# Another wait for GpSimd's first low part at the entry to the experts

**Profiler page.** One profiled execution on the slowest core, in us unless ns is written; L12 is line 12 of the kernel. 1 busy time (PEld: TensorE's weight loads), 2 busy tenths in 40 slices (PEclk: granted clock), 3 DMA queues, 4 the chain that ended last, 5 costly groups with the idle time before them and its releaser, 6 DMA issues.

```text
span 277.3 us, 5091 instructions; the slowest of 8 cores (275.5 to 277.3 us)
## 1 busy us (share of the span) xinstructions
PE 237.6 (86%) x1612; PEld 206.1 (74%) x1612; DVE 198.0 (71%) x576; ACT 190.5 (69%) x538; POOL 164.5 (59%) x203
## 2 busy tenths in 40 slices
PE   2778988868798899999998763699999989999991
PEld 1355655756687788879886643599999989999991
DVE  0568885798765788898898698387777765555554
ACT  1179886238989999999999864257676556666620
POOL 3068001623669876885567044858888669888822
PEclk9989999999999999999999997579999999999998
DMA  4640920284004999324003001374666554660001
GB/s 106 137 151 0 251 57 0 56 222 103 0 5 116 265 314 302 116 117 77 2 0 64 14 1 40 81 201 128 177 175 174 169 171 132 193 181 11 2 0 38
DMA packets 11291, 30.14 MB, mean 109 GB/s; under 512 B 2561, under 2 KB 4482, under 8 KB 10626
## 3 DMA queue, kind: packets, MB, share of 16 engines
q1 hardware_dynamic: 9280, 19.53, 25.8%
q0 software_dynamic: 1440, 10.03, 13.3%
q10 hardware_dynamic: 546, 0.27, 0.4%
HBM read 31.66 MB, written 0.26 MB: 115 GB/s over the span
## 4 chain that ended last, share of the span: by engine, by line
PE 41%; ACT 27%; DVE 22%; issue 4%; POOL 4%; DMA 1%; POOLq 0%; ACTq 0%; DVEq 0%
PE bank L1587 7%; PE bank L1589 7%; PE bank L1588 7%; ACT sb_b_probs L937 6%; ACT sb_probs L269 4%; ACT sb_normed L910 4%; PE bank L1611 3%; PE bank L1613 3%; PE bank L1612 3%; ACT sb_normed L917 2%; ACT sb_pT_h L276 2%; ACT sb_qTb L927 2%; PE bank L1152 2%; DVE sb_b_st L985 2%; DVE sb_b_magic L646 2%
## 5 line engine op out<-in xcount | busy, mean ns | idle before, releaser
L1328 POOL TENSOR_TENSOR sb_e_wl<-sb_e_raw,sb_e_wh 128x768 fp32r<-128x768 f32 x40 | 74.3, 1866 | 19.4 <-ACT sb_e_wh L1348 17.2
L1587 PE MATMUL bank<-sb_x_h,sb_e_wh 128*128 128x256 f32 x160 | 46.1, 288 | 0.0
L1588 PE MATMUL bank<-sb_x_h,sb_e_wl 128*128 128x256 f32 x160 | 45.7, 286 | 0.0
L1589 PE MATMUL bank<-sb_x_l,sb_e_wh 128*128 128x256 f32 x160 | 45.7, 286 | 0.0
L1388 ACT ACTIVATE sb_e_hid_h<-bank 128x256 fp32r<-128x256 f32 x40 | 15.4, 386 | 31.2 <-DVE bank L1517 23.4
L1348 ACT ACTIVATE sb_e_wh<-sb_e_raw 128x768 fp32r<-128x768 f32 x40 | 33.3, 842 | 0.0
L1587 PEld LDWEIGHTS bank<-sb_x_h,sb_e_wh 128*128 128x128 f32 x160 | 31.4, 196 | 0.0
L1588 PEld LDWEIGHTS bank<-sb_x_h,sb_e_wl 128*128 128x128 f32 x160 | 31.2, 195 | 0.0
L1589 PEld LDWEIGHTS bank<-sb_x_l,sb_e_wh 128*128 128x128 f32 x160 | 31.2, 195 | 0.0
L863 POOL TENSOR_TENSOR sb_b_probs<-sb_b_probs,sb_b_precip 128x256 f32<-128x256 f32 x32 | 21.3, 685 | 10.5 <-DVE sb_b_precip L1012 10.0
L910 ACT ACTIVATE sb_normed<-bank,sb_b_nbias,sb_b_nrstd 128x128 f32<-128x128 f32 x64 | 25.1, 525 | 1.4 <-POOL sb_b_nbias L856 1.4
(11 more groups left out here) (207 smaller groups left out, 682.3 us busy)
## 6 DMA issues: line engine op xcount, KB each, us to landing
sb_e_raw<-w_tiles SPq DMA_DIRECT2D x40, 384.0 KB, 3.8
sb_w<-w_pairs POOLq DMA_DIRECT2D x4, 1536.0 KB, 9.8
sb_wc_raw<-wc_pairs SPq DMA_DIRECT2D x4, 512.0 KB, 5.2
sb_wp<-wproj_pairs POOLq DMA_DIRECT2D x4, 512.0 KB, 8.7
sb_sel<-sel POOLq DMA_DIRECT2D x1, 1536.0 KB, 8.9
sb_xT<-xT SPq DMA_DIRECT2D x1, 256.0 KB, 4.3
sb_w_o<-w_oT SPq DMA_DIRECT2D x1, 256.0 KB, 4.1
sb_xres<-x SPq DMA_DIRECT2D x1, 256.0 KB, 4.6
```

What stands on the lines that cost most here:

```text
L1328: pool.tensor_tensor(w_l[k][:], e.raw[t % RAWS][:], w_h[k][:].bitcast(F32), ALU.subtract).then_inc(w_ready, 1)
L1587: pe.matmul(bank[:, 0:NT], w_h[k][:, col], e.x_h[:, c, :], start=(c == 0), stop=False)
L1588: pe.matmul(bank[:, 0:NT], w_l[k][:, col], e.x_h[:, c, :], start=False, stop=False)
L1589: mm = pe.matmul(bank[:, 0:NT], w_h[k][:, col], e.x_l[:, c, :], start=False, stop=(c == KC - 1))
```

**Timings so far.**

- median of 3 runs: 279.61 us (279.1 to 279.9)
- span of the profiled execution, slowest core: 277.3 us
- spans of all cores: 275.5 to 277.3 us
- TensorE matmul busy: 237.6 us (86%)
- VectorE busy: 198.0 us (71%)
- ScalarE busy: 190.5 us (69%)
- GpSimd busy: 164.5 us (59%)
- 40 low parts of GpSimd: 74.3 us, 1866 ns each

**Computes.**

```
x = layernorm(x + attn(x))
x = layernorm(x + xattn(x, ctx))          # catq = fp8(cat / smooth); out = catq @ wproj.T
# ffn(x):
logits = x @ gate_w.T                     # 32 experts, the 4 best are taken
w = softmax(logits) at the 4 best, scaled to sum 1
large = sum over experts of (silu(x @ Wg) * (x @ Wu) * cw_large) @ Wd    # 32 x 96
small = the same over 16 chunks of 128, with cw_small
x = layernorm(x + large + 0.05 * small)
```

**Patch.** GpSimd waits for `gate_low` instead of the first count of `x_normed` before it makes the low part of tile 0. Nothing else is altered: batch 1's root and the wait for both normed batches follow as before.

```
         norm.root(pool, 0, FIRST)
-        pool.wait_ge(x_normed, 1)
+        pool.wait_ge(gate_low, 1)
         split_low(0)
         for b in range(1, NB):
             norm.root(pool, b, FIRST + b)
         pool.wait_ge(x_normed, NB)
         for t in range(1, TILES):
             split_low(t)
```

**Forecast.** The serial chain led by VectorE at the entry to the experts was taken to set the end; the subtraction's 1.51 us came off whole, 279.61 - 1.51 = 278.10 us, predicted 278.1, range 277.0 to 279.1.

**After the run.** The kernel needs nearly the same time, 0.43% less.

With the change the kernel takes 278.23 us (median of 22 runs, 277.22 to 279.97) against 279.59 us before (22 runs, 278.45 to 280.6). The ratio is 0.9957 with a 95% interval of 0.9946 to 0.9969: 1.2 us less, between 0.9 and 1.5 (the two medians lie 1.36 us apart, the two means 1.2). The profiled execution is the slowest of the 22: 279.97 us, with a span of 278.2 us on its slowest core, core 3.

What follows compares the result with a forecast made beforehand.

Steps and rivals of the forecast that it cites:

- for 1.51 us: Last rounding subtraction of stage B: 1.93 us beside GpSimd's low part of tile 0, 0.42 alone; GpSimd's work costs it 1.51.
- the sum: Whole kernel: the 1.51 us lost by the subtraction is taken off the end, 279.61 - 1.51 = 278.10 us.
- the strongest way to the other side: Entry: moved low part stretches VectorE's float32 output sum and moments, delays batch 1's root; 280.6 us; chance of slower 0.04.
- A reason that held only in part: VectorE beside the moved low part: pieces reading PSUM or in float32 keep their length; such a piece took 0.42 us.
- Two readings of the rows: Entry: subtraction and low part end together; batch 1's root, at 173.90 us before, is ready at 172.39 with the change.
- The step that fell short: End of the entry: turn, logits and first expert product all move up by the whole 1.51 us.
- The clock: Expert tiles: half clock returns to full at 183 us; if at the same moment as before, only about 0.75 gained (278.86).

**Why the prediction was right, and where it fell short.**

Some names first. The entry is the stretch from batch 0's norm on VectorE to the first expert product on TensorE. In it TensorE turns batch 0's normed x and then makes batch 1's eight output products; the last four of them need the result of VectorE's last rounding subtraction of stage B.

**The cause.** The kernel is faster because VectorE's last rounding subtraction of stage B no longer runs beside GpSimd's low part of tile 0. It took 1.93 to 1.95 us before and takes 0.42 or 0.43 with the change, on every core. With the low part moved behind both norms, and so nowhere near the gate weights, the subtraction also took 0.42 us and the kernel 277.73 us against 279.32; with the low part cut in two, the first half where the whole had been, it ended 0.28 us behind GpSimd's first half, as it had ended 0.29 us behind the whole. I had read GpSimd as the one that holds VectorE up, for 1.51 us: that is what the subtraction lost. The whole time fell by less, 1.2 us.

**What else in the sum held.** The low part ran for 1.83 to 1.85 us from the end of the gate weights' low part, VectorE's pieces beside it (low part of x 0.42, output sum 0.48, moments 0.43) kept their length, and the root of batch 1 was not held up where it mattered: on the slowest core GpSimd had been idle for 0.90 us. So what I had named as the strongest way to the other side, stretched float32 pieces and a late root, did not come. A trace of the late root is there: on cores at full clock the low part ends about as the root is wanted, and their best entry is 7.60 us against 7.52 with the low part moved behind the norms.

**A reason that held only in part.** I had written that what reads PSUM or is float32 keeps its length beside GpSimd. The pieces beside the moved low part read PSUM or a single float32 input, and they kept their length. But a float32 subtraction with two inputs in SBUF, later in the kernel, took 2.10 us and ended 0.56 us behind GpSimd's; it never ran without GpSimd, but its end suggests that the type did not protect it. Two readings of the rows were off by less: the subtraction had ended 0.29 us behind the low part and not together with it, and 173.90 us was where batch 1's root began, not where it was ready.

**The step that fell short** is the one by which the whole 1.51 us reach the end of the entry: "turn, logits and first expert product all move up by 1.51 us". From batch 0's norm to the first expert product it was 9.46 us before; with the change it was 8.52 on seven of eight cores, a gain of 0.95 us. With the subtraction short, the turn of x and the eight output products on TensorE end last. At a granted clock of 0.50 (1.2 GHz) they take 2.4 us from the turn's start, at 1.00 (2.4 GHz) 1.4; before, with the subtraction in between, it was 3.3 to 3.4 at either clock. In the kernel before, the turn and the first four products were hidden behind the long subtraction, so I saw only the last four (1.05 us) on the chain and counted the rest as free.

That TensorE is what limits the entry was tested twice. With the low part halved and the subtraction at 1.12 us instead of 0.42, the entry was 8.65 us on the one core whose turn ran at half clock, hardly longer than 8.52. And with 14 unused products on TensorE ahead of the turn, in both kernels, the entries came to lie 2.0 us apart instead of 1.0 (7.03 and 9.06 us), though the measured times of these two differ by 1.05 us only.

A second profile of the changed kernel had five cores at full clock with 7.60 to 7.95 us, 1.5 to 1.9 us off: there turn and products were done after 1.4 to 1.8 us, largely before the clock fell, while in the kernel before the last four products took 1.03 or 1.04 us, at half clock, on all eight cores. Over both profiles of the changed kernel the 16 cores average 8.25 us, 1.2 us below before's 9.47, which agrees with the 1.2 us (0.9 to 1.5) of the ratio.

**The clock** was the right thing to doubt, but in the wrong place. I let it bend the gain through the moment at which it comes back in the expert tiles. From the first expert product to the end, though, all eight cores averaged 98.7 us before, 98.9 and 98.6 in the two profiles of the change: nothing was lost or won there that these profiles can tell. It bent the gain at the entry. With 14 unused products that kept TensorE busy ahead of the turn, all turns ran at full clock and the stretch averaged 7.03 us with the change, against 8.44 and 8.07 us in its two profiles without these products.

**The number.** 278.1 us with a range of 277.0 to 279.1 was forecast, 278.23 measured. It comes out close because cores that gain 0.95 us and cores that gain up to 1.9 mix to 1.2. That the mixture lies near 1.51 is luck: the sum had one gain for all cores, and no half-clock core got it.

**What to carry to other kernels.**

When an instruction on VectorE is several times as long as its twin of the same shape, look at what GpSimd runs beside it: if it ends a constant short time behind GpSimd's end, move the one of the two that nobody waits for. Look first at VectorE instructions with two inputs in SBUF, but not only there. Then ask, before the sum is closed, which engine is hidden behind the long instruction: the gain ends where that one's work ends, and if it is TensorE behind an idle stretch, that work has two prices, and both belong in the range.

**What the runs showed of the hardware.**

- VectorE's subtraction was held by GpSimd until the end of GpSimd's instruction: in bf16 it took 1.93 us instead of 0.42 and ended 0.29 us behind GpSimd's, or behind the first half when that was cut in two (0.28). Two other instructions with two inputs in SBUF also ended just behind GpSimd's: the same subtraction as scalar_tensor_tensor (0.54 us behind) and one in float32 (0.56 us behind); neither ran without GpSimd beside it, so their own lengths are not shown. Pieces with one input from PSUM kept their 0.42 and 0.48 us beside the moved low part, and one with a single float32 input in SBUF its 0.43. I had expected only the fast form to be held. The Trainium skill, page "SBUF — State Buffer", section "Who interferes with whom", says it this way: a VectorE instruction with two SBUF inputs contends with a GpSimd instruction that reads SBUF, because its second input comes through a read interface that both share. The traces agree with that, and its account of an exclusive lock fits the halved low part, behind whose end the subtraction ended just as it had behind the whole.
- A single SBUF input did not always protect VectorE: a tensor_scalar on 128x1024 uint16 took 0.43 us with GpSimd idle and 0.72 beside GpSimd's float32 product of 128x256.
- The turn of x ran at half clock on 1, 1 and 2 of 8 cores in three profiled executions and on 7, 3 and 3 in three others, all without the added products. In one execution a core at half clock and one at full clock had waited 3.65 and 3.64 us ahead of the turn. The Trainium skill, page "TensorE: Matmul & The Clock Gate", section "What's actually happening", has the monitor behind the clock run freely, not started anew by the kernel, so that the same work meets it at different points; the cores of one execution that differ agree with that.
- With fourteen unused products in the wait the turn took 0.44 us or less, as at full clock, on all 8 cores of both kernels. They gave 0.8 to 0.9 us of the whole time on the kernel before (279.32 to 278.53 us), though they add work to TensorE.
